# Last stage of a mixture-of-experts block: when each chunk's upper half is loaded, and which queue stores

### Which function is being tuned?

```python
x = x + tanh(g_xattn) * xattn(layernorm(x), ctx, ctx)      # 16 heads, causal
h = layernorm(x).reshape(-1, 128)
probs = softmax(h @ router_w + router_b)
top_w, top_idx = top_k(probs, 2)
comb = sum(top_w[..., None] * one_hot(top_idx, 8), axis=1)
output = zeros_like(h)
for e in range(8):
    output += comb[:, e:e+1] * (gelu(h @ expert_up[e].T) @ expert_down[e].T)
x = x + tanh(g_ffn) * output
```

### What does the change do?

VectorE keeps how full the last expert's list is after each chunk, as eight more entries of `count`, by one more instruction for each chunk in `place_rows`; the arithmetic that turns counts into numbers of turns runs on 16 entries instead of 8. SyncE reads, for each chunk, the number of the last expert's turns that hold its tokens, waits for those turns' scatters, and loads that chunk's upper half. The eight stores are issued by ScalarE, after its last expert turn. The small integer rows move into an unused part of `w_raw`.

```diff
-        count = sb("count", [1, NE])
...
+        count = sb("count", [1, NE + NC])
+        late_row = w_raw[:].rearrange("p a b -> p (a b)")[0:1, PARTS * REC:4 * P]
+        end_at = late_row[:, 0:0 + NE].bitcast(I32)
+        turns_i = late_row[:, NE:NE + NE + NC].bitcast(I32)
+        turns = late_row[:, NE + NE + NC:NE + NE + NC + NE + NC].bitcast(I32)
...
@@ SyncE
             for c in range(NC):
                 sp.dma_start(lows[:, CH * c:CH * c + CH], sums[0, :, CH * c:CH * c + CH]).then_inc(low_in[c], 16)
+            for c in range(NC):
+                t = sp.value_load(turns[0:1, NE + c:NE + c + 1], min_val=1, max_val=MOST_TURNS)
+                for part in range(PARTS):
+                    sp.wait_ge(added[part], (before_last + t) * 16 + ADDED0)
+                sp.dma_start(highs[:, CH * c:CH * c + CH], sums[1, :, CH * c:CH * c + CH]).then_inc(high_in[c], 16)
             for part in range(PARTS):
                 sp.wait_ge(added[part], done * 16 + ADDED0)
-            for c in range(NC):
-                sp.dma_start(highs[:, CH * c:CH * c + CH], sums[1, :, CH * c:CH * c + CH]).then_inc(high_in[c], 16)
-            for c in range(NC):
-                sp.wait_ge(final_ok, c + 1)
-                sp.dma_start(out[0:ROWS, :].rearrange("(b s) d -> s b d", s=P)[:, CH * c:CH * c + CH],
-                             x_all[:, CH * c:CH * c + CH, :]).then_inc(rows_in, 16)
@@ ScalarE, after the expert turns
+            for c in range(NC):
+                act.wait_ge(final_ok, c + 1)
+                act.dma_start(out[0:ROWS, :].rearrange("(b s) d -> s b d", s=P)[:, CH * c:CH * c + CH],
+                              x_all[:, CH * c:CH * c + CH, :]).then_inc(rows_in, 16)
@@ VectorE
-            def place_rows(turn):
+            def place_rows(turn, c):
 
                 chain.step(nc.vector.tensor_tensor(place[:], place[:], sel[:], ALU.mult))
+                dve.wait_ge(place_read, c + 2)
+                chain.step(nc.vector.tensor_scalar(count[:, bass.ds(c + NE, 1)], next_at[0:1, NE - 1:NE],
+                                                   float((NE - 1) * ROOM), None, ALU.subtract))
                 chain.wait()
...
-            chain.step(nc.vector.tensor_tensor(count[:], next_at[0:1, :], room_at[0:1, :], ALU.subtract))
+            chain.step(nc.vector.tensor_tensor(count[:, 0:NE], next_at[0:1, :], room_at[0:1, :], ALU.subtract))
```

More of the change, by code:

```diff
@@ L60 @@
 CHUNK_STEPS = 8
-BODY_STEPS = 82
+BODY_STEPS = 84
 SENT0 = 16
@@ L189, in flamingo_block @@
         pad_rec = sb("pad_rec", [P, PARTS, REC])
-        count = sb("count", [1, NE])
[L191 to L194, removed]
+        count = sb("count", [1, NE + NC])
[3 more added lines that the diff above has]
+        turns = late_row[:, NE + NE + NC:NE + NE + NC + NE + NC].bitcast(I32)
+        parts_i = late_row[:, NE + NE + NC + NE + NC:NE + NE + NC + NE + NC + NE + NC].bitcast(I32)
         blk = w_raw[:].rearrange("p a b -> p (a b)")[:, 0:PARTS * REC].rearrange("p (a c) -> p a c", a=PARTS)
@@ L815, in step @@
                 if places_due and j == 3:
-                    place_rows(1 - turn)
+                    place_rows(1 - turn, placed)
                 if routes and j == (3 if ends else 4):
@@ L856, in _ @@
             take_places(NC - 2)
-            place_rows(0)
+            place_rows(0, NC - 2)
             normalise(NB - 1, 1, False)
@@ L870, in _ @@
             take_places(NC - 1)
-            place_rows(1)
+            place_rows(1, NC - 1)
             dve.wait_ge(place_read, NC + 1)
-            chain.step(nc.vector.tensor_tensor(count[:], next_at[0:1, :], room_at[0:1, :], ALU.subtract))
+            chain.step(nc.vector.tensor_tensor(count[:, 0:NE], next_at[0:1, :], room_at[0:1, :], ALU.subtract))
             chain.step(nc.vector.tensor_copy(end_at[:], next_at[0:1, :]))
```

### What does the profiler show before the change?

How to read it: one execution, slowest core, us unless ns; L and a number is a source line. 1 busy time by engine, 2 the same in 40 slices (tenths; PEclk the granted TensorE clock), 3 DMA queues, 4 the chain that set the end, 5 groups by cost and what they waited for, 6 DMA issues and landing times.

```text
span 487.3 us, 14089 instructions
## 1 busy us (share of the span) xinstructions
PE 425.7 (87%) x4502; PEld 329.2 (68%) x4502; DVE 328.1 (67%) x1127; ACT 308.5 (63%) x890; POOL 259.5 (53%) x313
## 2 busy tenths in 40 slices
PE   2988799999999999999999996907999999999900
PEld 2554466666666676766667664806999999999900
DVE  3798365878888798887988895822556564454553
ACT  1687888989898898988989894611433433434300
POOL 5456743442467385673856817670565555555520
PEclk9999899999999999999999998655999999999975
DMA  4429300000000000000100001122333334232559
GB/s 125 130 87 275 115 1 3 2 2 3 1 25 23 6 30 13 17 29 0 35 12 17 30 3 54 41 88 64 91 90 109 90 83 120 72 93 73 148 175 287
DMA packets 43137, 32.42 MB, mean 67 GB/s; under 512 B 4464, under 2 KB 38768, under 8 KB 43104
## 3 DMA queue, kind: packets, MB, share of 16 engines
q1 hardware_dynamic: 38528, 22.30, 16.8%
q0 software_dynamic: 4576, 9.71, 5.7%
HBM read 18.50 MB, written 13.50 MB: 66 GB/s over the span
## 4 chain that ended last, share of the span: by engine, by line
PE 78%; DVE 6%; DMA 5%; ACT 3%; issue 3%; POOL 2%; SPq 1%; POOLq 0%; DVEq 0%; ACTq 0%
PE bank L1026 14%; PE bank L1014 13%; PE bank L1153 13%; PE bank L1004 11%; PE bank L1144 11%; PE bank L1000 6%; PE bank L1129 2%; PE bank L1041 2%; DMA halves<-probs,ids 2%; PE bank L1034 2%; POOL records L398 1%; DMA KT<-halves 1%; DVE rows_sb L627 1%; PE bank L1043 1%; PE bank L961 1%
## 5 line engine op out<-in xcount | busy, mean ns | idle before, releaser
L518 ACT ACTIVATE probs<-bank,nmax 128x128 f32<-128x128 f32 x512 | 143.8, 396 | 23.0 <-DVE nmax L665 23.0
L462 POOL DMA_INDIRECT halves<-probs,ids x75 | 72.6, 967 | 68.0 <-DVE probs L924 51.9
L665 DVE TENSOR_REDUCE nmax<-bank 128x4 f32<-128x512 f32 x128 | 83.0, 687 | 37.8 <-PE bank L1004 34.9
L599 ACT ACTIVATE rows_sb<-bank 128x384 f32<-128x384 f32 x100 | 49.1, 491 | 93.0 <-PE bank L1144 90.8
L398 POOL DMA_INDIRECT records<-record,places x64 | 63.8, 996 | 50.5 <-DVE places L789 34.8
L541 ACT COPY probsT<-bank 128x512 f32<-128x512 f32 x128 | 75.8, 618 | 7.5 <-PE bank L1014 5.7
L1153 PE MATMUL bank<-KT,rows_sb 128*128 128x128 f32 x600 | 71.8, 277 | 0.0
L1014 PE MATMUL bank<-ident,probs 128*128 128x128 f32 x512 | 71.0, 283 | 0.0
L1153 PEld LDWEIGHTS bank<-KT,rows_sb 128*128 128x128 f32 x600 | 69.7, 194 | 0.0
L1014 PEld LDWEIGHTS bank<-ident,probs 128*128 128x128 f32 x512 | 55.8, 142 | 17.9 <-issue 17.9
L1004 PE MATMUL bank<-Kx,Qx 32*128 32x512 f32 x384 | 61.8, 425 | 0.0
(11 more groups left out here) (162 smaller groups left out, 640.2 us busy)
## 6 DMA issues: line engine op xcount, KB each, us to landing
w_raw<-records SPq DMA_DIRECT2D x26, 207.0 KB, 2.8
x_all<-in_x SPq DMA_DIRECT2D x8, 256.0 KB, 2.9
rows_sb<-in_ctx SPq DMA_DIRECT2D x8, 256.0 KB, 3.1
down_raw<-in_L_ffn_expert_down SPq DMA_DIRECT2D x1, 2048.0 KB, 16.2
QT<-halves SPq DMA_DIRECT2D x8, 256.0 KB, 6.2
KT<-halves SPq DMA_DIRECT2D x8, 256.0 KB, 4.8
out<-x_all SPq DMA_DIRECT2D x8, 256.0 KB, 4.2
records<-pad_rec SPq DMA_DIRECT2D x8, 207.0 KB, 3.2
```

What stands on the lines that cost most here:

```text
L462: nc.gpsimd.indirect_dma_start(halves[:, :], bass.IndirectOffsetOnAxis(ids[:, part:part + 1].bitcast(U32), 0), y[:, part, :], None).then_i ...
L518: e = nc.scalar.activation(probs[:, p, h], bank[g][:, (h - HG * g) * P:(h - HG * g + 1) * P], ACT.Exp, bias=nmax[:, p, h:h + 1])
L665: nc.vector.tensor_reduce(nmax[:, p, HG * g:HG * g + HG], bank[g][:].rearrange("p (h k) -> p h k", h=HG), AX.X, ALU.max, negate=True).then ...
```

### How long did it take before?

| what | value |
|---|---|
| time, median of 3 (lowest to highest) | 486.12 us (485.94 to 486.23) |
| the profiled execution's own time | 489.06 us |
| its span in the trace | 487.3 us |
| TensorE busy | 425.7 us (87%) |
| VectorE busy | 328.1 us (67%) |
| ScalarE busy | 308.5 us (63%) |
| GpSimd busy | 259.5 us (53%) |
| DMA share and rate, 471.4 to 477.0 us | 0.80, 226 GB/s |
| DMA share and rate, 477.0 to 481.8 us | 1.18, 314 GB/s |
| DMA share and rate, 481.8 us to the end | 0.86, 258 GB/s |
| one load of an upper chunk, 256 KB, issue to landing | 4.8 us median of 8 |
| one store of a chunk, 256 KB, issue to landing | 4.2 us median of 8 |

### Faster or slower?

The edit saved 0.77% of the run time.

The changed kernel took 483.15 us (median of 10; 481.85 to 485.08) against 486.72 us for the kernel before on the same chip (median of 10): ratio 0.9923, 95% interval 0.9901 to 0.9946, so 2.6 to 4.8 us faster. The profiled execution took 483.76 us, its span is 481.9 us (before 487.3).

What follows compares the result with a forecast made beforehand. The prediction took transfers to bound the last stage: 4.7 us gained, less 3 for the delayed scatter, less 0.2 for routing, about 1.5, plus 0.5 for overlap, gives 2.0 us: 484.1 us, range 480.8 to 487.2.

Steps and rivals of the forecast that it cites:

- The last stage is bound by transfers, not by an engine: Last stage, from the last scatter to the end: transfers set its time, no engine does; total gain forecast 2.0 us.
- Two upper loads were to be left after the last scatter: After the last scatter: with three turns assumed, two upper loads remain; upper loads end near 477.7 instead of 481.1 us.
- The last scatter was to be 3 us late: Last turn's scatters, crowded by upper loads: 3 us taken off the gain, the last scatter landing near 474.5 us.
- The tail from the last addition to the end: Stores at the end: with fewer queued, the tail shrinks from 5.5 to about 4.2 us, a store's median.
- VectorE's additions of the lower rows were not to bind: VectorE's lower additions, 4.89 us, end before the last scatter lands near 474.5 us and don't bind.
- Another 0.5 us was added for stores that overlap loads: Last stage: stores overlapping loads add 0.5 us to the gain, from about 1.5 to 2.0 us.
- One more instruction in routing at 0.1 us: Routing, on the chain for the last two chunks: the extra instruction costs about 0.1 us each, 0.2 in the sum.
- The way to a slower result: Second and third turns: scatters nearly stand still, 3.4 us each; last lands near 478, time 488 us; chance of slower 0.15.

### Why was the prediction right in direction and too small in size?

The main cause: while the last expert's turns were still being scattered, the kernel before held all eight upper loads (the loads of each chunk's upper rows) back, and the DMA engines moved 192 GB/s. Issuing seven of the eight in that time raised it to 302 GB/s. All times "from the mark" below count from VectorE's copy of routing data in the last turn, at 461.12 us before and 460.96 us after. From the mark to the end, the same 6.1 MB moved at 292 GB/s in 20.94 us instead of at 236 GB/s in 26.18 us. With the stores alone on ScalarE's queue the kernel took 486.06 us (ratio to before 0.9991, interval 0.9967 to 1.0016); with the loads per chunk alone, the stores back on SyncE, 482.64 us (0.9913, 0.9883 to 0.9942). With four loads instead of one left for after the last scatter it took 485.24 us, and the last stretch 23.97 us.

A gain of 2.0 us was forecast, to 484.1 us; the changed kernel took 483.15 us beside 486.72 us for the kernel before, a gain of 3.6 us, ratio 0.9923 (0.9901 to 0.9946). Step by step:

- The last stage is bound by transfers, not by an engine: right. From the last scatter's landing on, TensorE, ScalarE and GpSimd are busy for 0.00 us in either profile, and VectorE's last addition waits for its load. The bytes from the mark to the end are the same in all six kernels profiled (length times rate gives 6.0 to 6.2 MB), so the stretch is as long as its mean rate is low: 25.71 us at 235 GB/s with only the stores moved, 21.01 us at 293 GB/s with the numbers of turns read into registers before the expert loop.
- Two upper loads were to be left after the last scatter, ending 6.3 us behind its landing: mis-sized. The forecast took the last expert to have three turns, which no row showed. It has four: GpSimd reads the number of turns once for each expert, the last time at 444.1 us in the changed kernel (first fence below), and four turns of three scatters each begin after that (second fence, the first scatter of each). Only the last chunk's load had to wait for the fourth. Seven loads had left before the landing at 471.89 us and one was left; it landed 4.3 us behind the scatter, where before it was 9.65 us. So the term was 5.35 us and not 3.4.

```profile
L457 POOLq TENSOR_LOAD <-w_raw x8: 293/372/502, 320.8 to 444.1; - x8
```

```profile
447.96 0.96 POOL L462 DMA_INDIRECT halves<-probs,ids  x1 [1.64 <-DVE probs L931]
...
453.08 0.96 POOL L462 DMA_INDIRECT halves<-probs,ids  x1 [1.64 <-DVE probs L931]
...
458.20 0.95 POOL L462 DMA_INDIRECT halves<-probs,ids  x1 [1.64 <-DVE probs L931]
...
464.89 0.96 POOL L462 DMA_INDIRECT halves<-probs,ids  x1 [3.21 <-DVE probs L931]
```

- The last scatter was to be 3 us late because it would share the DMA engines with the upper loads: this step failed. It took 3.98 us instead of 2.77, and landed 0.6 us later counted from the mark (10.93 us instead of 10.31). The forecast's price was taken from a scatter among the loads of the lower rows (6.21 us), eight of which were issued in 7.22 us. The upper loads leave thinner: between two of them SyncE reads a number of turns and does three waits, so most are 1.15 us apart. With the numbers of turns read before the expert loop, which packed the loads to some 0.9 us, the last scatter took 5.63 us. So the delay is real, but smaller at the spacing of this kernel; each figure is from one trace.
- And even where the delay came, it cost nothing: the kernel with the packed loads took 482.56 us (ratio 0.9923, 0.9896 to 0.9951), the changed kernel 483.15. A scatter that lands late because the DMA engines carry needed bytes is paid back behind it: from its landing to the end it was 8.03 us there, instead of 10.01. To deduct the delay from the gain was the wrong kind of sum here.
- The tail from the last addition to the end was to shrink from 5.5 to 4.2 us: it shrank to 5.0 (476.91 to 481.9 us). The last store was issued only at 477.8 us, 0.9 us after the last addition, behind those ahead of it in its queue, the first of which had left at 471.74 us.
- VectorE's additions of the lower rows were not to bind: right for the end, as the last upper addition waited 0.90 us for its load. But the other seven could start only at 471.01 us, when the lower ones were done, and the first store left after them.
- Another 0.5 us was added for stores that overlap loads: not borne out by itself. With only the stores moved to ScalarE's queue they overlapped more, the last upper load took 7.54 us instead of 5.50, and the time stayed the same.
- One more instruction in routing at 0.1 us for each of the last two chunks: right, 0.08 us for each in the chain.
- The way to a slower result, scatters that nearly stand still: not seen, even at 5.63 us.

For the stretch from the mark to the end the forecast comes to 2.2 us (routing lies ahead of it). The loads landing sooner are worth 1.95 us more than forecast and the smaller delay 2.4 us more; the tail is worth 0.8 us less and the overlap 0.5 us less: together 5.2 us, as profiled (26.18 less 20.94). Errors on both sides partly cancel, so that 484.1 us came as near as it did is in part luck.

One thing stays open. In the profiled pair the last stretch is 5.2 us shorter, while the timed difference is 3.6 us with an interval up to 4.8. The profiled execution of the kernel before was a long one, 489.06 us against the median of 486.72. With only the stores moved, in a profiled execution of 485.73 us, the last stretch took 25.71 us, 4.8 us above the changed kernel's. The part ahead of the mark varies: in two kernels that are alike up to there, the kernel before and the one with only its stores moved, the mark lies at 461.12 and 458.29 us. Whether the eight new instructions cost something in the attention loop beyond the 0.08 us seen for each of the last two can't be told from these runs.

### What carries over to other kernels?

In a last stage of transfers, look for a stretch in which the DMA rate is low because of a wait that is wider than the data needs, and let each piece wait for its own data only: the gain is about the bytes that move into the gap, divided by the rate. Here 1.3 MB more had moved when the last scatter landed (10.93 us at 302 GB/s against 10.31 us at 192); at the 264 GB/s of the rest of the kernel before that is 5.0 us by estimate, less 0.6 us for the later landing, and the stretch became 5.2 us shorter. Moving an issue to another queue without moving bytes into a gap won nothing here (0.9991). When a small transfer on the chain is slowed by useful traffic, don't simply subtract its delay from the gain; compare the mean rate of the whole stage, from one mark to the end, before and after.

### What did the runs show of the hardware that was not expected?

- On SyncE a load whose start hangs on a number read from memory left every 1.15 us where it had no scatter to wait for, though its issue takes 0.36 us; the rest is the register read and the waits. Two neighbours in the kernel with per-chunk loads and the stores back on SyncE, by the chain of waits (L307 is the register read, L309 the waits, L310 the load):

```profile
468.42 0.36 SPq L310
...
468.82 0.27 SPq L307
...
469.13 0.15 SPq L307
...
469.39 0.05 SPq L309
...
469.56 0.36 SPq L310
```

- The same scatter of 128 rows, the last one, took 2.50 and 2.77 us where no upper load had been issued, 3.4 to 3.98 us behind or among loads 1.15 us apart (three kernels), and 5.63 us among loads some 0.9 us apart.
